# Order of the P V units at the end of an attention stage: one unit held back, gate scaled first, last unit halved

### Which function is being tuned?

```python
xn = _layernorm(x)
q, k, v = split(einsum('bnd,ed->bne', xn, W_qkv))
attn = softmax(einsum('bnd,bmd->bnm', q * DIM ** -0.5, k))
s = einsum('bnm,bmd->bnd', attn, v)            # P V
g = _silu(_L1_ffn_ref(xn, W_r, W_k, W_v, mu_r, mu_k))
x = x + s * g                                  # DIM = 1024, 2048 tokens on each core
```

### What was edited?

A queue holds one unit (V projection in the first quarter, P V later) back from the tile that it stood in, so that each tile works off the unit left by the tile before and leaves one of its own. The unit that is left at the end of the loop runs behind the last transposes. Then all eight banks are open to the units. The row sums of the last tile are spread behind the matmuls of the first unit of the last quarter. In each P V unit VectorE multiplies the reciprocal row sums with the gate ahead of waiting for the matmuls, and then the result with the accumulator. The last unit is done in two parts of 256 queries.

```diff
--- before.py
+++ after.py
@@ -742,50 +742,77 @@
             rb_tok[q] = DVE.did(ve.tensor_copy(fp(RB + (q % 2) * 1024 + i * 256, 128), PS[:, b * 512:b * 512 + 128]))
             bank_free[b] = rb_tok[q]
 
-        def av_unit(q, dc):
+        def av_mms(q, dc, lo=0, hi=512):
             for tt in range(NT):
                 PE.after(v_tok[tt, dc // 4])
             for j in range(4 * q, 4 * q + 4):
                 PE.after(pt_tok[j, 0], pt_tok[j, 1])
             b = bank()
-            mm = mms(ps(b), [(S[:, VV + tt * 1024 + dc * 128:VV + tt * 1024 + (dc + 1) * 128],
-                              bf(PT0 + (q % 2) * 8192 + tt * 512, 512)) for tt in range(NT)])
+            mm = mms(ps(b, hi - lo), [(S[:, VV + tt * 1024 + dc * 128:VV + tt * 1024 + (dc + 1) * 128],
+                                       S[:, PT0 + (q % 2) * 8192 + tt * 512 + lo:PT0 + (q % 2) * 8192 + tt * 512 + hi])
+                                      for tt in range(NT)])
             pt_free[q % 2] = mm
+            return b, mm
+
+        def av_scale(q, dc):
+
             n = q * 8 + dc
-            ov = fp(OUTC[n % 4], 512)
-            DVE.after(mm, rb_tok[q], o_tok.get(n - 4))
-            t = mul(ov, ps(b), fp(RB + (q % 2) * 1024, 512))
+            DVE.after(rb_tok[q], gc_tok[n], o_tok.get(n - 4))
+            rbuf_free[q % 2] = mul(fp(OUTC[n % 4], 512), fp(RB + (q % 2) * 1024, 512), bf(GC + (n % 4) * 512, 512))
+
+        def av_out(q, dc, b, mm, lo=0, hi=512):
+            n = q * 8 + dc
+            ov = fp(OUTC[n % 4], 512)[:, lo:hi]
+            DVE.after(mm, xc_tok[n])
+            t = mul(ov, ps(b, hi - lo), ov)
             bank_free[b] = t
-            rbuf_free[q % 2] = t
-            DVE.after(t, gc_tok[n])
-            t = mul(ov, ov, bf(GC + (n % 4) * 512, 512))
-            DVE.after(t, xc_tok[n])
-            t = DVE.did(ve.tensor_add(ov, ov, fp(XC + (n % 4) * 1024, 512)))
+            DVE.after(t)
+            t = DVE.did(ve.tensor_add(ov, ov, fp(XC + (n % 4) * 1024, 512)[:, lo:hi]))
             fin_free[n % 4] = t
             SYN.after(t)
-            o_tok[n] = dma(SYN, out[dc * 128:(dc + 1) * 128, q * 512:(q + 1) * 512], ov, o_sem[n % 4])
+            o_tok[n] = dma(SYN, out[dc * 128:(dc + 1) * 128, q * 512 + lo:q * 512 + hi], ov, o_sem[n % 4])
             if n + 4 < 32:
                 fin_load(n + 4)
 
+        def av_unit(q, dc):
+            b, mm = av_mms(q, dc)
+            av_scale(q, dc)
+            av_out(q, dc, b, mm)
+
+
+        late = collections.deque()
         for j in range(NT):
             q, i = j // 4, j % 4
             scores(j)
             if j:
                 spread(j - 1)
             if q == 0:
-                for _ in range(6):
-                    v_unit(*vq.popleft())
+                late.extend(lambda u=vq.popleft(): v_unit(*u) for _ in range(6))
+                while len(late) > 1 or (late and i == 3):
+                    late.popleft()()
             else:
-                av_unit(q - 1, 2 * i)
-                av_unit(q - 1, 2 * i + 1)
+                late.extend([lambda q=q, d=2 * i: av_unit(q - 1, d), lambda q=q, d=2 * i + 1: av_unit(q - 1, d)])
+                while len(late) > 1:
+                    late.popleft()()
             if q < 3:
                 y_unit(2 * i, q + 1)
                 y_unit(2 * i + 1, q + 1)
             recip(j)
             p_transpose(j)
+        late.popleft()()
+        bank_free[0:4] = s_free * 4
+        bank_free[4:6] = p_free
+        ring.extend([0, 1, 2, 3, 4, 5])
+        first = av_mms(3, 0)
         spread(NT - 1)
-        for dc in range(NC8):
+        av_scale(3, 0)
+        av_out(3, 0, *first)
+        for dc in range(1, 7):
             av_unit(3, dc)
+        two = [(av_mms(3, 7, lo, lo + 256), lo) for lo in (0, 256)]
+        av_scale(3, 7)
+        for u, lo in two:
+            av_out(3, 7, *u, lo, lo + 256)
         SYN.after(*[o_tok[n] for n in range(28, 32)])
 
     return nc
```

### Where does the old version spend its time?

How to read it: one execution, slowest core, us unless ns; L and a number is a source line. 1 busy time by engine, 2 the same in 40 slices (tenths; PEclk the granted TensorE clock), 3 DMA queues, 4 the chain that set the end, 5 groups by cost and what they waited for, 6 DMA issues and landing times.

```text
span 1264.2 us, 16472 instructions; the slowest of 8 cores (1260.6 to 1264.2 us)
## 1 busy us (share of the span) xinstructions
PE 1191.4 (94%) x5728; PEld 547.4 (43%) x5728; DVE 592.3 (47%) x833; ACT 299.5 (24%) x398; POOL 123.4 (10%) x220
## 2 busy tenths in 40 slices
PE   1899999999999999999999786999999999999988
PEld 1344444444444444444444332444444444444443
DVE  3344121444446377144446488233134456556555
ACT  2333211233234211123234412333110101101110
POOL 1011111110111111111104012110000000000000
PEclk9899999999999999999999898999999999999999
DMA  9754844545454485355529647452000012123233
GB/s 202 200 89 85 194 81 71 100 101 112 100 106 67 67 195 93 65 115 104 110 54 151 116 84 131 86 101 83 1 1 1 1 43 80 52 78 83 84 84 117
DMA packets 56963, 116.52 MB, mean 92 GB/s; under 512 B 6704, under 2 KB 14896, under 8 KB 56880
## 3 DMA queue, kind: packets, MB, share of 16 engines
q0 software_dynamic: 31104, 65.03, 31.5%
q1 hardware_dynamic: 25776, 50.43, 12.9%
HBM read 159.47 MB, written 20.97 MB: 143 GB/s over the span
## 4 chain that ended last, share of the span: by engine, by line
PE 87%; DVE 8%; ACT 2%; issue 2%; DMA 1%; DVEq 0%; SPq 0%; ACTq 0%
PE PS L147 85%; DVE S L151 3%; PE PS L712 1%; DVE S L467 1%; DMA S<-xtok 1%; DVE S L426 1%; DVE S L465 1%; PE PS L259 1%; DVE S L463 1%; DVE S L246 1%; ACT S L265 0%; DVEq L62 0%; DVE CB L696 0%; ACT S L395 0%; ACT S L554 0%
## 5 line engine op out<-in xcount | busy, mean ns | idle before, releaser
L147 PE MATMUL PS<-S 128*128 128x512 bf16 x5248 | 1156.1, 383 | 33.6 <-DVE S L151 13.9
L147 PEld LDWEIGHTS PS<-S 128*128 128x128 bf16 x5248 | 514.6, 99 | 659.8 <-issue 61.1
L151 DVE TENSOR_TENSOR S<-S,PS 128x512 bf16<-128x512 bf16 (+1 forms) x128 | 88.0, 688 | 236.2 <-PE PS L147 171.8
L151 DVE TENSOR_TENSOR S<-S 128x512 f32<-128x512 f32 (+4 forms) x124 | 98.6, 795 | 46.7 <-ACT S L554 31.5
L299 ACT ACTIVATE S<-PS 128x512 bf16<-128x512 f32 x96 | 57.3, 597 | 223.7 <-PE PS L147 217.0
L700 ACT ACTIVATE S<-PS,CB 128x2048 bf16<-128x2048 f32 x16 | 31.5, 1967 | 247.9 <-DVE CB L698 247.9
L351 DVE TENSOR_SCALAR S<-S 128x512 f32<-128x512 f32 x32 | 13.7, 427 | 146.7 <-ACT S L346 146.7
L696 DVE TENSOR_REDUCE CB<-PS 128x1 f32<-128x1024 f32 x32 | 39.2, 1225 | 49.2 <-PE PS L739 31.0
L124 POOL DMA_DIRECT2D S<-wg x48 | 27.1, 565 | 307.0 <-PE PS L147 281.0
L638 DVE CAST S<-PS 128x512 bf16<-128x512 f32 x32 | 22.1, 691 | 55.4 <-PE PS L147 55.1
L151 DVE TENSOR_TENSOR S<-PS,S 128x512 f32<-128x512 f32 x32 | 22.1, 691 | 45.5 <-PE PS L147 45.5
(11 more groups left out here) (63 smaller groups left out, 484.1 us busy)
## 6 DMA issues: line engine op xcount, KB each, us to landing
S<-wg POOLq DMA_DIRECT2D x48, 256.0 KB, 4.1
S<-wu POOLq DMA_DIRECT2D x48, 256.0 KB, 4.7
S<-wd POOLq DMA_DIRECT2D x16, 768.0 KB, 7.4
S<-xtok SPq DMA_DIRECT2D x16, 512.0 KB, 17.9
S<-xt SPq DMA_DIRECT2D x16, 512.0 KB, 16.5
x1s<-S SPq DMA_DIRECT2D x16, 512.0 KB, 2.6
S<-x1s SPq DMA_DIRECT2D x32, 256.0 KB, 3.7
out<-S SPq DMA_DIRECT2D x32, 256.0 KB, 2.4
```

The source lines that it names most:

```text
L147: ins = te.matmul(dst, l, r, start=(i == 0), stop=(i == n - 1))
L151: return DVE.did(ve.tensor_mul(o, a, b))
```

### How long did it take before?

| | before |
|---|---|
| timed runs, us | 1265.99, 1475.0, 1498.23 |
| profiled execution, its own time, us | 1265.23 |
| its span, slowest core / fastest core, us | 1264.2 / 1260.6 |
| TensorE matmul busy | 1191.4 us, 94% of the span |
| VectorE busy | 592.3 us, 47% |
| ScalarE busy | 299.5 us, 24% |
| mean granted TensorE clock, by core | 0.984 to 0.986 |
| chain that ended last | TensorE 87%, VectorE 8%, ScalarE 2%, issue 2%, DMA 1% |

### What was expected?

TensorE was taken to set the attention stage's pace. Savings of 4.3 (idle time), 2.2 (clock) and 1.4 us (tail) sum to 7.9 us, so 1266.0 becomes 1258 us, between 1254 and 1263.

### Faster or slower?

Run time went down by 0.67%.

| | before | change |
|---|---|---|
| timed runs, us | 1264.9, 1265.99, 1475.0, 1498.23 | 1255.61, 1256.48, 1256.6, 1257.07 |
| median, us | 1370.49 | 1256.54 |
| span of the slowest core in the profile, us | 1264.2 | 1254.5 |
| mean granted clock, by core | 0.984 to 0.986 | 0.987 to 0.988 |

The two long runs of before are left out of the comparison: in a later run of the same kernel of such a length (1472.99 us) four cores were held at a granted clock of 0.825 to 0.844 instead of 0.984. The ratio is then 0.9933, with a 95% interval of 0.9915 to 0.995. That is 0.67%, or 8.5 us of 1265.4, the mean of the two short runs. The forecast of 1258 us, counted from the 1266.0 us of one run, was right in direction, and its range holds the 1256.54 us.

What follows compares the result with a forecast made beforehand.

Steps and rivals of the forecast that it cites:

- The hole at the end of the attention stage: TensorE idles 4.6 us behind the last tile's transposes; a held-back 3.46 us unit and earlier gate scaling save 4.3 us.
- the subtraction that closed the hole: Behind the last transposes, 4.6 us idle less the 3.46 us unit and about 0.87 us of VectorE leaves about 0.3 us.
- The clock: In the 5.2 us behind TensorE's idle time the granted clock was 0.53; most of the 2.2 us lost returns.
- The end: Behind the last matmul, three full VectorE operations become two on half the columns; sixteen more matmuls cost 0.2 us: 1.4 us saved.
- The way to a slower kernel: Scaling, ahead in VectorE's order, waits for gate load and old store, delaying copies and maxima 1 us per tile: 1274 us.

### Where the forecast was right and where it failed, point by point

**The hole at the end of the attention stage was the place, and the held-back unit is the main cause of the gain.** The forecast was that TensorE, 4.6 us almost without work between the last transposes and the eight units of the last quarter, would get a 3.46 us unit to do there, and that one VectorE operation less in front of the copies would take off 0.87 us more, 4.3 us together. Measured on one core of each kernel: the transposes end 3.45 us earlier, counted from the stage's first row maximum (198.93 instead of 202.38 us), and the copies of P come 0.94 us sooner behind them (3.51 instead of 4.45 us), 4.4 us together. The wait that is left is 0.2 us, where the forecast had 0.3. With the held-back unit alone put into the old kernel the time fell by 5.1 of the 8.5 us (ratio 0.996); with everything but it, by 2.2 us.

**The step that failed is the subtraction that closed the hole.** The forecast took the unit's 3.46 us and the operation's 0.87 us from the 4.6 us and called the rest, 0.3 us, the hole that is left. It put at nothing, without a reason, what accumulator bank the next unit finds. By that subtraction the held-back unit alone leaves 1.1 us. Measured with it alone, the wait was 1.82 us on every core: the next unit started 0.94 us behind the copies' end and not 0.14 us, because it had to wait until VectorE had taken the held-back unit out of its bank. These 0.8 us are lacking in the gain of that kernel: its last eight units and their end became 1.5 us shorter, where the clock alone brings 2.3 us. The change does not wait there, because it also moves the spread of the row sums behind the first unit, which so gets a free bank; the forecast named neither this move nor the opening of the other banks in its sum. That its 0.3 us came true was therefore in part luck. Which of the two does how much is read from the order of the program; no run made one without the other.

**The clock was the second half of the hole's price, and it was caused by the hole.** The forecast took 2.2 us from the granted clock, 0.53 for 5.2 us behind the hole and 1.00 afterwards. With the old kernel's hole filled by 17 matmuls of no use, which change no other work, the clock stayed at 1.00 and the eight units and their end took 2.30 us less (30.59 instead of 32.89 us). Without the held-back unit, TensorE stood for 3.65 us and the clock fell to 0.51 again. The two levels are 2.4 GHz at 1.00 and 1.2 GHz at 0.5. The Trainium skill ("TensorE: Matmul & The Clock Gate", section "What's actually happening") says that the slow state is the default and that activity releases it; the traces agree, as matmuls whose results nobody reads kept the clock up as well as useful ones.

**The end was sized rightly, by two errors that cancel.** Three VectorE operations behind the last matmul became two on half the columns; the forecast was 1.4 us saved, though its own figures (2.6 less 1.1 less 0.2) make 1.3. Last matmul to last VectorE operation went from 2.64 to 1.16 us, 1.5 us. The sixteen matmuls more cost 0.03 us where the forecast had 0.2, and the spread, now between the units, costs about 0.12 us (27.91 us for the eight units with it between them, 27.79 us with it ahead of them), where the forecast had nothing. That leaves 1.36 us (30.59 us with the clock kept up and the old end, 29.23 us in the change). Doing the last unit whole costs 0.54 us of that, so somewhat more than half comes from scaling the gate ahead.

**The sum.** 4.3 + 2.2 + 1.4 = 7.9 us were forecast; the parts measured 4.4 + 2.3 + 1.4 = 8.1 us. The stage, first row maximum to the end of the span, became 8.1 us shorter on the mean of cores 0 to 3 (242.2 to 234.1). The ratio of 0.9933 makes 8.5 us of the whole kernel; the 0.4 us between lie inside its interval (6.3 to 10.8 us), as the start of the stage varies by more than 3 us from core to core. The forecast of 1258 us also started 0.6 us too high, from one run of 1266.0 us instead of the 1265.4 us of the two short runs.

**The way to a slower kernel did not come.** The worry was that the scaling, now ahead in VectorE's order, would hold up row maxima and copies in each of the 16 tiles, to 1274 us. In the change the time to the last transposes is shorter by just the one unit that was moved (3.45 us), the same with the scaling ahead as without it, so it cost nothing in those tiles.

### What carries over to other kernels?

Look for work of the busiest engine that only has to be done some time, and keep one unit of it back for the place where the pipeline drains; follow the result buffers through that place in the order of the program, or the unit behind the held-back one waits for its buffer. Price a hole on TensorE as its length plus the slow stretch behind it: here 4.6 us of hole brought another 2.3 us, and 3.65 us brought 1.3 to 2.9 us, by core. Whatever part of a combination does not need the matmul's result can be done ahead of it.

### What did the runs show of the hardware?

- 17 matmuls added to the old kernel, with results nobody reads, made it 2.5 us faster (ratio 0.998): the granted clock stayed at 1.00 where it had been 0.53.
- After 1.82 us without matmuls (the held-back unit put alone into the old kernel) the clock was still 1.00; after 3.65 us (the change without the held-back unit) it was 0.51 over 6.2 us on one core, where before the change it was 0.53 over 5.2 us.
- The same 3.65 us without matmuls cost different cores different amounts: the eight units behind it took 30.8 to 30.9 us on cores 0 to 3 and 29.3 us on core 7, against 27.9 us where the clock stayed at 1.00.
- A VectorE operation on 128x256 f32 took 0.42 to 0.43 us, one on 128x512 0.69 us: half the columns are 0.6 of the time, so halving the last unit gains less than half.
